# Second edge stage of a graph network as a pipeline with a cycle between each hand-over of engines

**Profiler page.** How to read it: one execution, slowest core, us unless ns; L and a number is a source line. 1 busy time by engine, 2 the same in 40 slices (tenths; PEclk the granted TensorE clock), 3 DMA queues, 4 the chain that set the end, 5 groups by cost and what they waited for, 6 DMA issues and landing times. The chain is left out here.

```text
span 3617.6 us, 48401 instructions
## 1 busy us (share of the span) xinstructions
PE 2649.8 (73%) x10993; PEld 1916.9 (53%) x10994; DVE 1936.2 (54%) x5267; ACT 1329.5 (37%) x4140; POOL 1496.2 (41%) x1367
## 2 busy tenths in 40 slices
PE   0587777267676664589999956999999998367773
PEld 0443333055555543467777744777777776344442
DVE  9333223199999983322222134888888887411113
ACT  0221111055555541133333323666666665122221
POOL 4057777677777750000000004555555553420032
PEclk9888888689989986689999967999999999599997
DMA  3023333356666652040000015434444442121122
GB/s 134 36 92 115 115 114 115 114 173 182 183 181 179 179 132 70 1 93 1 0 0 0 0 41 199 113 109 113 113 112 113 112 113 72 54 70 43 50 77 81
DMA packets 183363, 343.43 MB, mean 95 GB/s; under 512 B 37948, under 2 KB 128560, under 8 KB 182055
## 3 DMA queue, kind: packets, MB, share of 16 engines
q0 software_dynamic: 79408, 220.16, 21.4%
q1 hardware_dynamic: 103909, 122.74, 10.5%
HBM read 246.99 MB, written 95.69 MB: 95 GB/s over the span
## 5 line engine op out<-in xcount | busy, mean ns | idle before, releaser
L1582 POOL DMA_INDIRECT e_got<-table,e_take x416 | 462.1, 1111 | 1038.4 <-POOLq L1580 939.5
L782 POOL DMA_INDIRECT e_x<-table,e_rec x416 | 488.2, 1173 | 142.3 <-issue 113.0
L609 POOL DMA_INDIRECT edge_records<-pm_rec,pm_put x392 | 377.0, 962 | 235.4 <-POOLq L607 119.5
L800 PE MATMUL e_pss<-e_msg_a,e_same 128*125 128x256 f32 x832 | 283.8, 426 | 253.2 <-PEq L797 253.1
L800 PEld LDWEIGHTS e_pss<-e_msg_a,e_same 128*125 128x125 f32 x832 | 165.1, 209 | 317.5 <-issue 292.6
L819 ACT ACTIVATE e_prod<-e_x,e_rec 128x64 f32<-128x64 f32 x1248 | 308.9, 333 | 0.0
L647 PE MATMUL pm_psw<-pm_M,pm_r 128*128 128x512 f32 x392 | 232.8, 725 | 97.3 <-PEq L644 96.3
L1259 ACT ACTIVATE m_hid<-m_psh,m_bn 128x375 f32<-128x375 f32 x320 | 178.6, 608 | 324.4 <-ACTq L1254 324.4
L1193 DVE SCALAR_TENSOR_TENSOR x_nodes<-m_pso,m_weights,x_nodes 125x256 f32 (+1 forms) x200 | 82.1, 477 | 377.2 <-DVEq L1189 377.2
L801 PE MATMUL e_pss<-e_msg_b,e_same 128*125 128x256 f32 x832 | 274.2, 414 | 0.0
L1597 PE MATMUL e_pss<-e_msg,e_same 128*125 128x256 f32 x832 | 256.3, 390 | 3.6 <-PEq L1594 3.6
(11 more groups left out here) (353 smaller groups left out, 5203.6 us busy)
## 6 DMA issues: line engine op xcount, KB each, us to landing
e_rec<-edge_records SPq DMA_DIRECT2D x104, 536.0 KB, 4.4
mw<-in_fW SPq DMA_DIRECT2D x16, 512.0 KB, 10.4
ro_rows<-rows_by_expert SPq DMA_DIRECT2D x64, 128.0 KB, 2.0
out_by_expert<-ro_y SPq DMA_DIRECT2D x64, 128.0 KB, 1.7
e_x<-table,e_rec POOLq DMA_INDIRECT x416
e_got<-table,e_take POOLq DMA_INDIRECT x416
rows_by_expert<-sums SPq DMA_DIRECT2D x4, 1600.0 KB, 21.9
edge_records<-pm_rec,pm_put POOLq DMA_INDIRECT x392, 2.4
```

What stands on the lines that cost most here:

```text
L609: pool.indirect_dma_start(S.rec, bass.IndirectOffsetOnAxis(put[e.slot][:, j:j + 1], 0), rec[e.slot][:, j, :], None).then_inc(out[e.slot], 16)
L782: pool.indirect_dma_start(x[e.slot][:, j, :], None, S.table1, bass.IndirectOffsetOnAxis(idx[:, j, D:D + 1], 0)).then_inc(x_in[e.slot], 16)
L800: nc.tensor.matmul(to, same[s][:, j, :], ma[s][:, j, C:C + D], start=True, stop=False)
L1582: pool.indirect_dma_start(got[e.slot][:, j, C:C + T2], None, S.table2, bass.IndirectOffsetOnAxis(take[e.slot][:, j:j + 1], 0)).then_inc(go ...
```

**Starting point.**

- time, median of 3 runs: 3614.26 us (3613.08 to 3615.16)
- profiled execution: 3619.42 us, span 3617.6 us
- PE busy over the span: 2649.8 us, 73%
- DVE busy: 1936.2 us, 54%
- ACT busy: 1329.5 us, 37%
- POOL busy: 1496.2 us, 41%
- second edge stage: from about 2190 to about 3060 us of the span

**Reference program.**

```python
x0, x1 = _split(atom_feature)                  # 64 scalars, 64 vectors of 3
s0, s1 = _lin(x0[src], x1[src], ls0, ls1)      # rows of the source node of each edge
h0, h1 = _fctp(s0, s1, sh1, t1_00, t1_11, t1_01, t1_10)
h0, h1 = _lin(h0, h1, lh0, lh1)
sc = jax.nn.leaky_relu(h0) @ lsc * INV_MUL
full = jnp.concatenate([sc, jnp.zeros((sc.shape[0], 3 * MUL), sc.dtype)], axis=-1)
act = jax.nn.softmax(full, axis=-1)            # over 256, 192 of them zero
o0, o1 = _fctp(h0, h1, sh1, t2_00, t2_11, t2_01, t2_10)
tp2_flat = jnp.concatenate([o0, o1.reshape(o1.shape[0], 3 * MUL)], axis=-1)
msgs = act * tp2_flat
agg = jax.ops.segment_sum(msgs, dst, num_segments=atom_feature.shape[0])
return atom_feature + agg
```

**Change tried.**

- Six gather buffers for four, three main-product buffers for two, three message buffers for two; the main-product and message buffers are now views of the node-sum tile, which this stage doesn't otherwise use. yx, exp, Z and t get two buffers each.
- All engines run the same cycle c = -4 to 105 (15 passes of a loop of six cycles, the rest unrolled at both ends). In cycle c PE transposes group c + 3, does the main product of c + 2, the sums of c - 1 and the hidden product of c + 3; ACT copies and rectifies for c + 3, copies the main product of c + 2, and does exponentials and vector messages of c + 1; DVE forms the dot product of c + 4, maximum and first product of c + 1, messages of c, sums of c - 2.
- The main product is 192 columns wide, not 256. Its last 64 columns come from one product over 128 rows: the hidden product now writes its 64 rows twice (M = 128), ACT rectifies the first copy and plainly copies the second, and w_scalar is [0.99 W; 0.01 W]. ACT thus has one more instruction in a group.

```diff
+RING, LEAD, TRAIL = 6, 4, 2
...
-    S.agg = sb("sums", [P, NT, D])
+    S.sums = sb("sums", [L, NT, D])
+    S.agg = S.sums[0:P, :, :]
     S.ident = sb("ident", [128, 128])
     S.ones = sb("ones", [128, 128])
-    S.wh = sb("w_hidden", [128, C])
-    S.wm = sb("w_main", [128, D])
-    S.lsc = sb("w_scalar", [C, C])
+    S.wh = sb("w_hidden", [128, 2, C])
+    S.wm = sb("w_main", [128, 3 * C])
+    S.lsc = sb("w_scalar", [128, C])
...
-                TS(S.wm[:, 3 * C:D], pz[5][:, 0:C], 0.01 * INV_MUL, None, ALU.mult)
...
-                TS(S.lsc[:, :], S.lsc[:, :], 0.99 * INV_MUL, None, ALU.mult).then_inc(s_cp, 1)
+                TS(S.lsc[0:C, :], S.lsc[0:C, :], 0.99 * INV_MUL, None, ALU.mult)
+                TS(S.lsc[C:128, :], S.lsc[C:128, :], 0.01 * INV_MUL, None, ALU.mult).then_inc(s_cp, 1)
...
-                nc.tensor.matmul(pz[5][:, 0:C], hT, S.lsc[:, :], start=True, stop=True)
...
+class Step:
+
+    def has(self, k):
+
+        return not self.edge or 0 <= self.c + k < G
+
+    def g(self, k):
+
+        return self.it * RING + (self.c + k)
+
+    def deep(self, k):
+
+        return (self.c + k) % RING
+
+    def three(self, k):
+
+        return (self.c + k) % 3
+
+    def two(self, k):
+
+        return (self.c + k) % 2
+
+    def use(self, k):
+
+        return self.it + ((self.c + k) // RING + 1)
+
+
+def steps(eng, body):
+
+    turns = (G - TRAIL - RING - 1) // RING
+    for c in range(-LEAD, TRAIL):
+        body(Step(0, c, True))
+    with eng.Fori(0, turns) as it:
+        for c in range(TRAIL, TRAIL + RING):
+            body(Step(it, c, False))
+    for c in range(TRAIL + turns * RING, G + TRAIL):
+        body(Step(0, c, True))
...
-        got = [tb(f"got{s}", [L, GT, C + T2]) for s in range(UNROLL)]
-        take = [tb(f"take{s}", [L, GT], I32) for s in range(UNROLL)]
-        yx = tb("yx", [128, GT * L])
-        rl = tb("relu", [C, GT * L])
-        cs = [tb(f"c{s}", [L, GT, D]) for s in range(2)]
-        ex = tb("exp", [L, GT, C])
-        mx, nm, Z = (tb(n, [L, GT]) for n in ("max", "neg_max", "Z"))
+        got = [tb(f"got{s}", [L, GT, C + T2]) for s in range(RING)]
+        take = [tb(f"take{s}", [L, GT], I32) for s in range(RING)]
+        yx = [tb(f"yx{s}", [128, GT * L]) for s in range(2)]
+        rl = tb("relu_and_hidden", [128, GT * L])
+        cs = [S.sums[:, s * GT:(s + 1) * GT, :] for s in range(3)]
+        ex = [tb(f"exp{s}", [L, GT, C]) for s in range(2)]
+        mx, nm = tb("max", [L, GT]), tb("neg_max", [L, GT])
+        Z = [tb(f"Z{s}", [L, GT]) for s in range(2)]
         ez = [tb(f"ez{s}", [L, GT]) for s in range(2)]
         shz = tb("scaled_unit", [L, GT, 3])
-        t, tq = tb("t", [L, GT, C]), tb("tq", [L, GT, C])
+        t = [tb(f"t{s}", [L, GT, C]) for s in range(2)]
+        tq = tb("tq", [L, GT, C])
         prod = tb("prod", [L, GT, 3, C])
         same = [tb(f"same{s}", [L, GT, P]) for s in range(2)]
-        msg = [tb(f"msg{s}", [L, GT, D]) for s in range(2)]
+        msg = [S.sums[:, s * GT:(s + 1) * GT, :] for s in range(3, 6)]
         ush = [tb(f"ush{s}", [L, GT, 3, C]) for s in range(2)]
         p_t = loc.enter_context(nc.psum_tensor("e2_pt", [128, 512], F32))
-        p_h = loc.enter_context(nc.psum_tensor("e2_ph", [C, 512], F32))
+        p_h = loc.enter_context(nc.psum_tensor("e2_ph", [128, 512], F32))
...
+                def hidden(i, k):
+                    pe.wait_ge(yx_ready, 1)
+                    pe.sem_inc(yx_ready, -1)
+                    nc.tensor.matmul(p_h[:, :], S.wh[:, :, :].rearrange("p a c -> p (a c)"), yx[i.two(k)][:, :],
+                                     start=True, stop=True).then_inc(h_ps, 1)
+
+                def main(i, k):
+                    pe.wait_ge(c_ps_free, 1)
+                    pe.sem_inc(c_ps_free, -1)
+                    for j in range(GT):
+                        nc.tensor.matmul(p_c[:, j // 2, (j % 2) * D:(j % 2) * D + 3 * C], yx[i.two(k)][:, j * L:(j + 1) * L], S.wm[:, :],
+                                         start=True, stop=True)
+                    pe.wait_ge(relu_ready, 1)
+                    pe.sem_inc(relu_ready, -1)
+                    for j in range(GT):
+                        o = (j % 2) * D
+                        ins = nc.tensor.matmul(p_c[:, j // 2, o + 3 * C:o + D], rl[:, j * L:(j + 1) * L], S.lsc[:, :],
+                                               start=True, stop=True)
+                    ins.then_inc(c_ps, 1)
...
-                def main():
-                    pe.wait_ge(yx_ready, 1)
-                    pe.sem_inc(yx_ready, -1)
-                    nc.tensor.matmul(p_h[:, :], S.wh[:, :], yx[:, :], start=True, stop=True).then_inc(h_ps, 1)
-                    pe.wait_ge(c_ps_free, 1)
-                    pe.sem_inc(c_ps_free, -1)
-                    for j in range(GT):
-                        nc.tensor.matmul(p_c[:, j // 2, (j % 2) * D:(j % 2 + 1) * D], yx[:, j * L:(j + 1) * L], S.wm[:, :],
-                                         start=(j % 2 == 0), stop=False)
-                    pe.wait_ge(relu_ready, 1)
-                    pe.sem_inc(relu_ready, -1)
-                    for j in range(GT):
-                        o = (j % 2) * D
-                        ins = nc.tensor.matmul(p_c[:, j // 2, o + 3 * C:o + D], rl[:, j * L:(j + 1) * L], S.lsc[:, :],
-                                               start=False, stop=(j % 2 == 1))
-                    ins.then_inc(c_ps, 1)
...
-                def body(c):
-                    turn_in(c + 2)
-                    sums(c - 1)
-                    main()
-                for c in range(3):
-                    turn_in(c)
-                    main()
-                with pe.Fori(0, G // UNROLL - 1) as it:
-                    for c in range(1, UNROLL + 1):
-                        body(c)
-                for c in range(G - 3, G - 2):
-                    body(c)
-                for c in range(G - 3, G):
-                    sums(c)
+                def body(i):
+                    if i.has(3):
+                        turn_in(i, 3)
+                    if i.has(2):
+                        main(i, 2)
+                    if i.has(-1):
+                        sums(i, -1)
+                    if i.has(3):
+                        hidden(i, 3)
+                steps(pe, body)
...
+                def body(i):
+                    if i.has(3):
+                        yx_copy(i, 3)
+                    if i.has(1):
+                        exps(i, 1)
+                    if i.has(2):
+                        c_copy(i, 2)
+                    if i.has(1):
+                        vectors(i, 1)
+                    if i.has(3):
                         relu()
...
+                steps(act, body)
...
+                def body(i):
+                    now, new, ahead, old = i.has(0), i.has(1), i.has(4), i.has(-2)
+                    v, vn = cs[i.three(0)], cs[i.three(1)]
+                    m, u, z, e = msg[i.three(0)], ush[i.two(0)], Z[i.two(0)], ez[i.two(0)]
+                    x = got[i.deep(4)]
+                    if old:
                         done(sum_ready)
...
+                    if new:
+                        done(c_ready)
+                        nc.vector.tensor_reduce(mx[:, :], vn[:, :, 3 * C:D], AX, ALU.max).then_inc(s_max, 1)
+                    if now:
+                        done(e_ready)
+                        TT(shz[:, :, :], geo(i.g(0))[:, :, 1:4], bc(e[:, :], 3, 2), ALU.mult).then_inc(s_shz, 1)
+                        STT(out=z[:, :], in0=e[:, :], scalar=float(3 * C), in1=z[:, :], op0=ALU.mult, op1=ALU.add).then_inc(s_z, 1)
+                    if new:
+                        done(s_max)
+                        TS(nm[:, :], mx[:, :], -1.0, 0.0, ALU.mult, ALU.min).then_inc(nm_ready, 1)
+                    if i.has(7):
+                        source(i, 7)
+                    if new:
+                        TT(tq[:, :, :], vn[:, :, 2 * C:3 * C], bc(geo(i.g(1))[:, :, 4], C, 2), ALU.mult).then_inc(s_tq, 1)
+                    if ahead:
+                        dve.wait_ge(got_in[i.deep(4)], 16 * GT * i.use(4))
+                        TT(prod[:, :, :, :], x[:, :, 2 * C:5 * C].rearrange("p t (k c) -> p t k c", k=3),
+                           bc(geo(i.g(4))[:, :, 1:4], C, 3), ALU.mult).then_inc(s_prod, 1)
+                    if old:
+                        _, bucket = nc.values_load_multi_w_load_instructions(
+                            S.bucket[0:1, bass.ds(i.g(-2) * GT, GT)], engines=DVE_ONLY, min_val=0, max_val=NT - 1,
+                            skip_runtime_bounds_check_because="the tile table is clamped to NT - 1 where it is made")
+
+                    def add(j):
+                        to = S.x[:, bass.ds(bucket[j], 1), :].rearrange("p a d -> p (a d)")
+                        return TT(to, to, pss[i.two(-2)][0:P, j // 2, (j % 2) * D:(j % 2 + 1) * D], ALU.add)
+                    if now:
+                        done(s_z)
```

(149 more changed lines are left out.)

69 lines of the change are left out of this document (10 added, 59 removed).

**Effect.** Faster: a run takes 2.5% less time than it did.

The changed kernel takes 3522.52 us (median of four runs, 3521.49 to 3525.92) against 3614.71 us: ratio 0.9747, 95% interval 0.9730 to 0.9764, 92 us less. The forecast was 3560 us with a range of 3540 to 3590 us: the side was right, the size was not (54 us forecast).

A forecast was written before the change was run, and what follows sets the result against it. The prediction took PE to bound the stage, with DVE next. From 3614 us it took off 62 us for shorter cycles and added 8 us for fill and drain: 3560 us, with a range of 3540 to 3590 us.

The forecast's parts named there:

- PE bounds the stage, so the 64 columns less lie on the path: Eight main-product matmuls a group: narrowing 256 to 192 columns saves PE 0.54 us, or about 0.45 if overlapped, all on the path.
- the waits of 0.4 us a group: PE in mid-stage: 0.4 us of waits beside some 7.6 us of work, its remaining waits following from DVE's.
- ACT's idle third: ACT in mid-stage: the extra copy of about 0.6 us a group falls into time when ACT is idle.
- the reordering, priced low: Cycle order of all engines: a cycle between producer and consumer, so most waits should go; no separate size given.
- The cycle after, 7.45 us: Steady cycle of the changed stage: about 7.45 us expected, 0.6 us less than the average before.
- its average before, 8.1 us: Steady cycle of the kernel before: 8.1 us on average, from which the saving of 0.6 us was counted.
- 104 x 0.6 = 62 us: Whole stage: 104 cycles, each 0.6 us shorter, save 62 us.
- PE's work after, 7.1 to 7.2 us: PE in the changed cycle: work falls from some 7.6 us to 7.1 or 7.2 us a group.
- DVE next, 7.2 to 7.4 us: DVE in the changed cycle: 6.9 us of work plus small gaps between dependent instructions give 7.2 to 7.4 us, beside PE.
- Fill and drain, +8 us: Stage ends: 110 cycles for 104; fill waits for three gathers more, drain is two short cycles longer, together about 8 us.

**Why the prediction was right in its side and wrong in its bound and its size.**

**Main cause of the 92 us.** The new order of the work, not the narrower main product, brought most of it. The old cycle was held by chains that ran round PE, ACT and DVE inside one cycle; the new order puts a cycle between each producer and its consumer. The order with all its buffers, but with the arithmetic of before, took 3547.0 us against 3617.6 us: 70.5 us. There PE ran without a gap, 7.57 us a cycle, where the old order took 8.2 us on average for the same work. The new arithmetic brought the other 22 us, and could only do so on top of the order: alone, in the old order, it made the kernel 205 us slower (3822.8 us). In short: 3617.6 us before, 3822.8 with the arithmetic alone, 3547.0 with the order alone, 3522.5 with both.

**"PE bounds the stage, so the 64 columns less lie on the path": wrong.** This is the step that failed. PE was 94.8% busy in a window of the kernel before, and the forecast took that for a bound, with the waits of 0.4 us a group as a mere consequence. Moving one ACT copy, the transposed tile's out of PSUM, ahead of two others in the kernel before left PE's work as it was and took 19 us off. The new arithmetic put into the old order lengthened the cycle to 10.2 us: the extra ACT copy of 0.6 us stood in the chain, the main product didn't, PE's gap ahead of the transposes grew to 1.43 us, and with the granted clock down to 0.83 the sums behind that gap took 4.77 us for 3.4 us. The forecast put the copy into ACT's idle third; that holds in the new order, and in the old one it doesn't. So the side came out right by some luck: the step on which most of the forecast gain rested makes the kernel slower when it stands alone, and the reordering, priced low, carried the result.

**The cycle after, 7.45 us: too long, and its average before, 8.1 us: too short.** From the first dot product to the last the intervals went from 8.185 to 7.27 us on average. Leaving out the first four, which are the fill, it is 8.20 and 7.34 us, and 99 x 0.85 = 84 us, where the forecast had 104 x 0.6 = 62 us (rounded down from 0.65). The forecast's 7.45 us also lay above both of its own bounds, 7.1 to 7.2 us for PE and 7.2 to 7.4 us for DVE, by a rest for which it gave no source. Beside the 0.45 to 0.54 us for the columns, its 0.65 us left the reordering 0.1 to 0.2 us a group; alone it is worth 0.65 us (8.20 less 7.55).

**PE's work after, 7.1 to 7.2 us: 0.3 to 0.4 us too high.** It is 6.8 us, 0.8 us less than the 7.57 us of the order with the arithmetic of before. The 64 columns less had been priced at 0.45 to 0.54 us from matmuls of 396 and 328 ns, and by the distances of starts about 0.35 us is left for them; but the doubled hidden product and the scalar product over 128 rows also shorten PE: weight loads for a 64-row or 64-column product weren't hidden (0.33 us idle ahead of the scalar product's loads), and these shapes cost 0.45 us a cycle more, a term that the forecast didn't have. In the change DVE bounds first, so that not all of it shows in the time.

**DVE next, 7.2 to 7.4 us: right, and it is the new bound.** Its regular cycle is 7.22 us, 7.72 us once in six at the loop's end. Giving the sums' PSUM back later, so that DVE doesn't wait for its own last addition, took 0.35 us off each cycle and 32 to 35 us off the time (3490.2 us).

**Fill and drain, +8 us: wrong sign.** The first four intervals took 21.6 us against 31.5 us, since the first cycles now hold little but the dot products of the groups ahead; the way from the start of the last dot product to the end of the last addition grew from 28.5 to 35.3 us. With 0.4 us less before the first dot product, the ends give 3.5 us back rather than cost 8. With 84.5 us of steady cycles that makes the 88.0 us by which the stage shrank (882.9 to 794.9 us, from the first copy of gather indices to the last addition, which before ended at 3071.6 us). Of the 93.4 us between the spans of the two profiled executions the other 5.4 us lie ahead of the stage (1.8 us) and behind it (3.6 us), where the cause was not looked into. So of the 38 us that the forecast missed, some 22 us are the cycle, 12 us the ends, and the rest lies outside the stage.

**Where depth comes in.** Six gather buffers in the old order gained 3.6 us, at the edge of what can be measured. In the new order, allowing four gathers in flight for six turned 92 us of gain into 197 us of loss (3814.8 us, cycle 10.06 us, DVE waiting 143 us in 500 for rows). Depth is needed for the order and is not itself the gain. What the old order's chains were worth one by one is only partly known: the late copy of the transposed tile 19 us, or 25.6 us once six buffers were there; the remaining 41 us up to the order's full worth (70.5 less 3.6 less 25.6) fit the chain through the exponentials, whose waits the trace shows, but that chain wasn't cut by itself.

**What to carry to other kernels.**

An engine that is 95% busy need not be the bound: a chain round the engines can set the cycle; follow one cycle's waits round and see whether they close, before pricing less work on that engine. Cut such chains first (a cycle between hand-over and use, with the buffers this takes), and then take work off the engine that has no gap left. When the cycle is regular to a few hundredths of a microsecond, look in it for waits of an engine for itself: a release told a little later, in the next cycle, can be as good, and here it was worth over a third of the whole change (35 us beside 92).

**What the runs showed of the hardware that was not expected.**

- Less work on TensorE, with one more copy on ScalarE, made TensorE slower: with a gap of 1.43 us in each cycle of 10.2 us the granted clock was 0.83 where it had been 1.00, and the 256-column matmuls of the sums took 540 ns on average where they had taken 389 ns. The gap's length alone doesn't tell the clock: with four gathers in flight in the new order TensorE stood idle some 2.6 us of each 10 us ahead of its transposes and was granted 0.90 (2300 to 2900 us). Why the first kernel was granted less than the second stays open.
- Products over 64 rows, or with 64 output columns, cost the neighbours something: the scalar product's weight loads began 0.33 us after the loads before had ended, those of the transposes 0.81 us behind the 64-column hidden product and 0.38 us behind the 128-column one, and with full shapes the same sequence of products was 0.45 us a cycle shorter, beside the columns saved.
- A wait of VectorE for its own previous instruction, with the semaphore work at the end of a cycle, held it idle for 0.46 us, and moving this wait behind other instructions took 0.35 us off the cycle. The Trainium skill, VectorE: DVE Perf Modes, section The DRAIN you can't avoid, says of a chain of copies that a semaphore after each costs nothing extra. Here a wait costs: the changed kernel's timeline of DVE shows two neighbours, of which the second doesn't wait for the first, 0.34 us apart, though each takes 0.42 us, and two additions of which the second does, in the last group of the stage, 0.66 us apart.

```profile
2502.52 0.42 DVE L1828 TENSOR_TENSOR sums<-e_exp,e_t 128x256 f32<-128x256 f32 x1
2502.86 0.42 DVE L1791 TENSOR_TENSOR x_nodes<-x_nodes,e_pss 125x256 f32 x1
...
2975.79 0.42 DVE L1791 TENSOR_TENSOR x_nodes<-x_nodes,e_pss 125x256 f32 x1 [1.08 <-DVEq L1751]
2976.45 0.42 DVE L1791 TENSOR_TENSOR x_nodes<-x_nodes,e_pss 125x256 f32 x1 [0.24 <-DVEq L1751]
```
